# Paced scatters and gathers, down weights in four pieces, gating inside the second attention half and a sixth filler matmul

## The edit

A plain step gets a sixth filler. GpSimd's scatters of the first layer wait for the step of the recurrence (two scatters per 1.2 steps); those of the second layer wait for the number of heads whose probabilities TensorE has transposed, at most six scatters ahead of two per head; the gathers wait for the same counter, one wait in four. The down weights come in four pieces, each as soon as the weights under it are read, the last behind the first slot rows. The first expert turn's transposes and gate product stand among the last operations of half 0. The shared down product stands beside the shared gate product, and VectorE copies it to the tile to which the routed rows are then added. SiLU becomes a tanh and three VectorE operations per four token tiles, in half 1 one sequence behind its attention output; the last such group stays behind half 1.

```diff
-            sp.wait_ge(weights_done, 2 * 128)
-            sp.dma_start(down1[:, :, :], w_down.rearrange("p (k n) -> p k n", n=P)).then_inc(experts_loaded, 16)
+            def load_down(c):
+
+                sp.wait_ge(weights_done, (8 * c + 8) * TOPK1)
+                for k in (10 * c, E1 // 4 + 10 * c):
+                    sp.dma_start(down1[:, k:k + 10, :], w_down[:, k * P:(k + 10) * P].rearrange("p (k n) -> p k n", n=P)) \
+                        .then_inc(experts_loaded, 16)
+
+            for c in range(3):
+                load_down(c)
...
                     load_slots(u, h, u)
+            load_down(3)
...
-                sp.wait_ge(y1_done, g + 1)
+                sp.wait_ge(y1_done, g + 2)
...
+                if n >= 4:
+                    pool.wait_ge(rnn_ready, n * 6 // 5 - 2)
...
+                    if n and k % 2 == 0:
+                        pool.wait_ge(tr_done, (n * TOPK1 + k) // 2 - 3)
...
                     pool.wait_ge(acc1_used, i - 15)
+                    if i % 4 == 2:
+                        pool.wait_ge(tr_done, 2 * (HB * PAIRS + (i - 16) // 4) + 1)
...
+            def gate_y1(m):
+
+                act.wait_ge(acc1_used, m * 32)
+                act.wait_ge(y1_done, m)
+                nc.scalar.activation(th_y.rearrange("p (n d) -> p n d", d=P), xn_tok[:, bass.ds(m * 4 - 4, 4), :],
+                                     ACT.Tanh, scale=0.5).then_inc(y1_silu, 1)
...
+                        elif j == 2 and x and not first:
+                            gate_y1(b - HB)
...
-                for p in (b0 * PAIRS + HB * PAIRS - 2, b0 * PAIRS + HB * PAIRS - 1):
-                    ctx_out(p, True)
+                ctx_out((b0 + HB) * PAIRS - 2, True)
+                if x == 0:
+                    xT_out(0, 0)
+                    nc.scalar.activation(ln_std[:, 0:1], ln_std[:, 0:1], ACT.Silu)
+                ctx_out((b0 + HB) * PAIRS - 1, True)
...
             attend_half(HB, 1)
-            for g in range(NG):
-                act.wait_ge(y1_ready, g + 1)
-                nc.scalar.activation(xn_tok[:, 4 * g:4 * g + 4, :], xn_tok[:, 4 * g:4 * g + 4, :], ACT.Silu) \
-                    .then_inc(y1_silu, 1)
+            gate_y1(NG)
...
-                    keep_warm(1)
+                    keep_warm(2)
...
-                up1(it, 0)
+                if rest:
+                    up1(it, 0)
...
+                turn_ctx(p - 2, p + 1 + x)
+                if x == 0:
+                    pe.wait_ge(qk_ready, p + 1)
+                    turn_slots(0, 0, 0)
+                values(2 * p - 2, p - 1, PAIRS - 1, 0, x, True)
+                values(2 * p - 1, p - 1, PAIRS - 1, 1, x, True)
+                project(p - 2, PAIRS - 2, None)
+                if x == 0:
+                    pe.wait_ge(gate_loaded, 16)
+                    pe.wait_ge(table_loaded, 32)
+                    for h in range(2):
+                        pe.reg_load(next_word[h], words[0:1, h:h + 1])
+                    up1(0, 0)
+                turn_ctx(p - 1, p + 1 + x)
+                project(p - 1, PAIRS - 1, None)
+
+            attend_half(0, 0)
+
+
+            pe.wait_ge(v_ready, HB * PAIRS + 1)
+            pe.wait_ge(ctxT_ready, HB * PAIRS)
+            turn_slots(0, 0, 1)
+            expert_turn(0, 0, False)
+            pe.wait_ge(experts_loaded, 16 * 8)
+            pe.wait_ge(o_evicted, HB)
+            expert_turn(0, 1)
...
+            def shared_down_mm(g):
+
+                pe.wait_ge(shared_ready, g + 1)
+                if g >= 2:
+                    pe.wait_ge(y1_filled, g - 1)
+                for s in range(4):
+                    n = 4 * g + s
+                    last = nc.tensor.matmul(ps_t[g % 2][:, P * s:P * s + P], hsT[0:F1, P * n:P * n + P], sd_w[:, :],
+                                            start=True, stop=True)
+                last.then_inc(shared_y, 1)
+
+            for h in range(2):
+                pe.wait_ge(y_out[h], NBODY + 1)
             for g in range(NG):
                 if g >= 2:
                     pe.wait_ge(shared_ready, g - 1)
                 nc.tensor.matmul(ps_y[0:F1, g % 2, :], sg_w[:, :], xnT[:, 512 * g:512 * g + 512],
                                  start=True, stop=True).then_inc(shared_mm, 1)
+                if g:
+                    shared_down_mm(g - 1)
+            shared_down_mm(NG - 1)
...
+                if k:
+                    dve.wait_ge(acc1_used, m * 32 + t4 * 8 + k)
+                V.scalar_tensor_tensor(out=xn_tok[:, n, :], in0=row, scalar=w8[:, n, k:k + 1],
+                                       in1=xn_tok[:, n, :], op0=ALU.mult, op1=ALU.add).then_inc(acc1_used, 1)
...
+            def output_part(m, k):
+
+                q = bass.ds(m * 4 - 4, 4)
+                th = th_y.rearrange("p (n d) -> p n d", d=P)
                 if k == 0:
-                    V.tensor_scalar(xn_tok[:, n, :], row, w8[:, n, 0:1], None, ALU.mult).then_inc(acc1_used, 1)
+                    dve.wait_ge(y1_silu, m)
+                    V.scalar_tensor_tensor(out=th, in0=th, scalar=1.0, in1=xn_tok[:, q, :],
+                                           op0=ALU.add, op1=ALU.mult).then_inc(y1_part, 1)
+                elif k == 1:
+                    dve.wait_ge(y1_part, m * 2 - 1)
+                    V.tensor_tensor(th, th, att[:, q, :], ALU.mult).then_inc(y1_part, 1)
                 else:
-                    dve.wait_ge(acc1_used, m * 32 + t4 * 8 + k)
-                    V.scalar_tensor_tensor(out=xn_tok[:, n, :], in0=row, scalar=w8[:, n, k:k + 1],
-                                           in1=xn_tok[:, n, :], op0=ALU.mult, op1=ALU.add).then_inc(acc1_used, 1)
+                    dve.wait_ge(y1_part, m * 2)
+                    V.scalar_tensor_tensor(out=x_tok[:, q, :], in0=th, scalar=0.5, in1=x_tok[:, q, :],
+                                           op0=ALU.mult, op1=ALU.add).then_inc(y1_done, 1)
...
+                    if x and not first and 3 <= j <= 5:
+                        output_part(b - HB, j - 3)
...
+            for g in range(NG):
+                dve.wait_ge(shared_y, g + 1)
+                V.tensor_copy(xn_tok[:, 4 * g:4 * g + 4, :], ps_t[g % 2][:, :].rearrange("p (n d) -> p n d", d=P)) \
+                    .then_inc(y1_filled, 1)
+            dve.wait_ge(y1_filled, NG)
+            dve.sem_inc(y1_done, 1)
             attend_half(HB, 1)
-
-            for g in range(NG):
-                q = slice(4 * g, 4 * g + 4)
-                dve.wait_ge(shared_y, g + 1)
-                dve.wait_ge(acc1_used, 32 * g + 32)
-                V.tensor_tensor(xn_tok[:, q, :], xn_tok[:, q, :],
-                                ps_y[:, g % 2, :].rearrange("p (n d) -> p n d", d=P), ALU.add).then_inc(y1_ready, 1)
-            for g in range(NG):
-                q = slice(4 * g, 4 * g + 4)
-                dve.wait_ge(y1_silu, g + 1)
-                chain(V.tensor_tensor(xn_tok[:, q, :], xn_tok[:, q, :], att[:, q, :], ALU.mult))
-                V.tensor_tensor(x_tok[:, q, :], x_tok[:, q, :], xn_tok[:, q, :], ALU.add).then_inc(y1_done, 1)
+            dve.wait_ge(o_evicted, B)
+            for k in range(3):
+                output_part(NG, k)
 
 
 def kernel(**inputs):
```

More of the change, by code:

```diff
@@ L156, in build @@
         hsT = gate1[:, 0:NTOK]
+        th_y = gate1[:, 0:512]
         w_low = under("w_low", 0, [P, 2 * HEADS * HD], F32R)
@@ L284, in build @@
         attn_loaded = sem("attn_loaded")
+        gate_loaded = sem("gate_loaded")
         experts_loaded = sem("experts_loaded")
@@ L328, in build @@
         shared_y = sem("shared_y")
-        y1_ready = sem("y1_ready")
+        y1_filled = sem("y1_filled")
+        y1_part = sem("y1_part")
         y1_silu = sem("y1_silu")
@@ L389, in _ @@
                 sp.dma_start(dst, src).then_inc(attn_loaded, 16)
-            sp.dma_start(gate1[:, :], w_gate).then_inc(experts_loaded, 16)
+            sp.dma_start(gate1[:, :], w_gate).then_inc(gate_loaded, 16)
             sp.wait_ge(table_ready, 2)
@@ L691, in attend, with xT_out @@
                             inputs_high(b + 1, x)
+                        elif j == 2 and x and not first:
+                            gate_y1(b - HB)
+            def xT_out(it, h):
+                act.wait_ge(x_turned[h], it + 1)
+                nc.scalar.copy(slots_xT[:, h, :], ps_rec[h][:, :]).then_inc(xT_ready[h], 1)
             def attend_half(b0, x):
@@ L707, in attend_half @@
                 probs_out((b0 + HB) * HEADS - 1, True)
-                for p in (b0 * PAIRS + HB * PAIRS - 2, b0 * PAIRS + HB * PAIRS - 1):
-                    ctx_out(p, True)
+                ctx_out((b0 + HB) * PAIRS - 2, True)
[3 more added lines that the diff above has]
+                ctx_out((b0 + HB) * PAIRS - 1, True)
             attend_half(0, 0)
             act.sem_inc(y_out[0], 1)
-            def xT_out(it, h):
-                act.wait_ge(x_turned[h], it + 1)
-                nc.scalar.copy(slots_xT[:, h, :], ps_rec[h][:, :]).then_inc(xT_ready[h], 1)
             def silu(it, h):
```

(47 more changed lines are left out.)

## The computation

```python
xn = layernorm(x)
s = recurrence(xn)                      # 256 steps: a gated cell and a small state cell, fused by gates
g = silu(moe(xn))                       # 8 experts, 2 per token, 128 -> 512 -> 128, capacity 640
x = x + s * g
xn = layernorm(x)
s = attention(xn)                       # 16 heads of 64, over the 256 tokens of each sequence
probs = sigmoid(xn @ router_w.T + bias) # 160 experts, the 8 best per token, weights scaled to sum 2.5
routed = sum_e w_e * (silu(xn @ w_gate[e].T) @ w_down[e].T)    # 128 -> 64 -> 128
shared = silu(xn @ w_gate_shared.T) @ w_down_shared.T
x = x + s * silu(routed + shared)
```

## Baseline

| what | value |
|---|---|
| time, median of 3 runs | 1902.0 us (1901.37 to 1907.69) |
| the profiled execution's own time | 1903.91 us |
| its span | 1902.1 us |
| TensorE matmul busy, of the span | 1766.3 us, 93% |
| VectorE, ScalarE, GpSimd busy | 1248.0, 884.8, 711.6 us |
| filler matmuls (line 795) | 656, 198.9 us busy |
| TensorE busy, granted clock, 120 to 190 us | 69.78 of 70 us, 1.00 |
| TensorE busy, granted clock, 620 to 740 us | 116.44 of 120 us, 1.00 |
| records of line 808 (two per step), 120 to 190 and 620 to 740 us | 62, 100 |
| TensorE and VectorE busy, 1700 to 1800 us (half 1) | 99.31, 87.05 of 100 us |
| granted clock, 1260 to 1274 us | 0.85 |

### One profiled run, no edit

The page is one execution under the profiler, slowest core; times in us unless marked ns, Lnnn a source line. Parts: engine busy times, 40 slices in busy tenths (PEclk is TensorE's granted clock), DMA queues, the critical chain, the costliest instruction groups (busy, mean ns, idle before and its releaser), DMA issues.

```text
span 1902.1 us, 49399 instructions
## 1 busy us (share of the span) xinstructions
PE 1766.3 (93%) x14357; PEld 1589.6 (84%) x14358; DVE 1248.0 (66%) x4519; ACT 884.8 (47%) x2900; POOL 711.6 (37%) x774
## 2 busy tenths in 40 slices
PE   4879999999999999567999999989999999999996
PEld 2558899999999777444999999979999799999996
DVE  5355454444445554565888888856666588888887
ACT  2212344444444222330566666645555565666664
POOL 1047000000000887401667777700000277776660
PEclk9879999999999999885999999989999999999998
DMA  9701011111100110030111111146666421111111
GB/s 373 301 33 51 21 39 36 36 39 39 34 27 27 31 32 24 27 147 9 50 46 51 50 51 51 51 159 195 197 198 196 134 52 50 50 48 47 47 47 44
DMA packets 153499, 149.33 MB, mean 79 GB/s; under 512 B 16931, under 2 KB 134374, under 8 KB 153062
## 3 DMA queue, kind: packets, MB, share of 16 engines
q1 hardware_dynamic: 130820, 100.98, 16.2%
q0 software_dynamic: 21760, 46.18, 8.3%
q10 hardware_dynamic: 866, 1.51, 0.3%
HBM read 70.95 MB, written 77.66 MB: 78 GB/s over the span
## 4 chain that ended last, share of the span: by engine, by line
PE 81%; DVE 9%; ACT 4%; issue 3%; DMA 2%; DVEq 0%; SPq 0%; POOL 0%; ACTq 0%; POOLq 0%
PE ps_t L1002 8%; PE ps_y L795 7%; PE ps_up L978 6%; PE ps_y L991 5%; PE ps_y L853 5%; PE ps_up L844 4%; PE ps_up L1102 4%; PE ps_t L1119 4%; PE ps_rec L946 4%; PE ps_rec L808 3%; PE ps_rec L810 3%; PE ps_t L813 3%; PE ps_t L811 3%; PE ps_rec L969 2%; PE ps_t L1020 2%
## 5 line engine op out<-in xcount | busy, mean ns | idle before, releaser
L527 POOL DMA_INDIRECT rows_g<-ys_dram,slot x256 | 245.4, 958 | 368.8 <-DMA ys_dram<-slots_y 267.3
L679 ACT ACTIVATE probs<-ps_up,negmax 128x256 f32<-128x256 f32 x512 | 240.9, 484 | 271.2 <-DVE negmax L1525 271.2
L517 POOL DMA_INDIRECT xs_dram<-xn_tok,slot x256 | 250.1, 977 | 194.4 <-DVE slot L1427 95.2
L1002 PE MATMUL ps_t<-v_sb,probsT 128*128 128x64 f32 x2048 | 258.5, 269 | 1.8 <-DVE ctx_sb L1508 0.6
L1002 PEld LDWEIGHTS ps_t<-v_sb,probsT 128*128 128x128 f32 x2048 | 249.3, 192 | 5.3 <-issue 5.1
L1305 DVE SCALAR_TENSOR_TENSOR mixn<-ps_rec,cols_sb,th_r 128x16 f32<-128x16 f32 x256 | 59.9, 234 | 228.4 <-PE ps_rec L810 128.0
L795 PE MATMUL ps_y<-zeros 128*128 128x512 bf16 x656 | 198.9, 382 | 0.0
L1525 DVE TENSOR_REDUCE negmax<-ps_up 128x2 f32<-128x512 f32 x256 | 164.7, 685 | 30.3 <-PE ps_up L978 30.0
L991 PE MATMUL ps_y<-misc,probs 128*128 128x128 f32 x1024 | 162.2, 281 | 0.7 <-ACT probs L679 0.5
L572 ACT ACTIVATE th_r<-ps_rec 128x16 f32<-128x16 f32 x256 | 46.2, 181 | 209.7 <-PE ps_rec L808 209.7
L799 PEld LDWEIGHTS ps_rec<-gin,misc 128*128 128x128 f32 x514 | 97.8, 190 | 46.4 <-DVE slot_to L1293 13.8
(11 more groups left out here) (244 smaller groups left out, 4504.3 us busy)
## 6 DMA issues: line engine op xcount, KB each, us to landing
xs_dram<-zeros SPq DMA_DIRECT2D x52, 512.0 KB, 13.1
xn_tok<-xs_dram SPq DMA_DIRECT2D x88, 256.0 KB, 2.9
ys_dram<-slots_y SPq DMA_DIRECT2D x84, 256.0 KB, 2.4
slots_x<-xs_dram SPq DMA_DIRECT2D x41, 128.0 KB, 2.1
ys_dram<-slots_y SPq DMA_DIRECT2D x40, 128.0 KB, 1.8
gate<-w_gate SPq DMA_DIRECT2D x1, 5120.0 KB, 19.2
down<-w_down SPq DMA_DIRECT2D x1, 5120.0 KB, 14.9
w_sb<-w POOLq DMA_DIRECT2D x16, 256.0 KB, 4.7
```

What stands on the lines that cost most here:

```text
L517: nc.gpsimd.indirect_dma_start(xs_dram, bass.IndirectOffsetOnAxis(ap=slot[:, n, k:k + 1], axis=0), xn_tok[:, n, :], None).then_inc(scatter ...
L527: nc.gpsimd.indirect_dma_start(rows_g[:, i % 16, :], None, ys_dram, bass.IndirectOffsetOnAxis(ap=slot[:, i // TOPK1, i % TOPK1:i % TOPK1 + ...
L679: nc.scalar.activation(probs[:, a, i, :], ps_s[a][:, T * i:T * i + T], ACT.Exp, bias=negmax[:, a, i:i + 1], accum_out=sums[:, j % 4, i, a: ...
L1002: last = nc.tensor.matmul(ps_ctx[:, P * i + HD * a:P * i + HD * a + HD], probsT[:, a, kc, P * i:P * i + P], v_sb[:, j % 2, kc, HD * a:HD * ...
```

## Expected

TensorE was taken to bound the kernel, its records filling 93% of the span. The terms summed as 1902 + 12 - 15.5 + 10.5 - 17 + 3 = 1895 us, between 1881 and 1908 us; faster 0.56, within 0.3% 0.32, slower 0.12.

## On the chip

Change in run time: +2.3%.

| | before | changed |
|---|---|---|
| time, median | 1903.62 us (8 runs, 1901.37 to 1908.92) | 1948.41 us (8 runs, 1945.17 to 1952.83) |
| span of the profiled execution | 1902.1 us | 1948.9 us |
| ratio to before, 95% interval | | 1.0229 (1.0213 to 1.0245) |

The change makes the kernel 2.3% slower. The page of the changed kernel: TensorE's busy share and granted clock in 40 slices of 48.7 us, then two groups (line, engine, operation, count, busy, mean, idle before).

A forecast was written before the change was run, and what follows sets the result against it.

The forecast's parts named there:

- the worst named case: Slower end of the forecast: filler paid in all 96 steps (+21 us), 21 inner operations at full length (+14 us), 1915 us.
- pacing the scatters: GpSimd's scatters: claimed to move nothing that TensorE waits for, being still done before their half ends; no size given.
- The sixth filler: Recurrence: about +8 us in the first 40 steps, about +4 us in the last 56, sum +12 us.
- The wait for the first slot rows: Between half 0 and the experts: TensorE's 15.4 us wait behind the down weights goes, -15.5 us.
- The shared down product moved to the middle: Shared expert's down product, 7.9 us, moves from the end beside the gate products, with evictions to wait for: +10.5 us.
- The end: After the move, three VectorE operations and one store are left: about 5 us in place of 22, -17 us.
- Half 1: Attention half 1: seven times three VectorE operations enter where VectorE is busy 87%, +3 us.

## Review

### Why the prediction was wrong

The forecast was 1895 us, a gain of 7 us, between 1881 and 1908 us, with 1915 us as the worst named case; measured were 1948.41 us against 1903.62 us before.

**Main cause: the order of two waits in front of GpSimd's scatters.** In attention half 0 every other scatter got a wait for TensorE's progress, placed ahead of the wait for the landing of the scatter two before. With two waits the one written second becomes an operation of its own on GpSimd's queue (124 records in the trace), and when it is the one that ends last, 0.72 us pass from its end to the scatter's start. That landing comes 2.23 us after its scatter's start, in the same instant in which GpSimd gets free from the scatter between (1.26 + 0.95 = 2.21 us). With the added wait ahead the next scatter starts 0.76 us after this instant, without it 0.30 us, so that two scatters take 2.99 us and not 2.53 us. The train of 256 scatters grew from 348.4 to 410.3 us and ended 37 us after half 0 did; the experts' first rows come from what the scatters write, so TensorE stood still for 42.0 us. The runs that show it: with these waits taken out of the changed kernel it took 1903.06 us; with the two waits only exchanged, 1905.72 us (one run, beside 1910.06 us for the kernel before); with waits in their place that had been met before the first scatter, 1946.26 us (one run); with the waits as they were but the landing of the scatter three before in place of two, 1902.82 us; and the kernel before with nothing but these waits added took 1936.42 us, 1.0166 of its time. The cost is neither the pacing nor the down weights in pieces.

**The step that failed** is the sentence that pacing the scatters moves nothing TensorE waits for, since they are still done before their half ends. It gave no number for this and took the wait itself as free. The profile before had the warning: the last scatter started at 1238.2 us, the chain's wait for the slot rows began at 1258.7 us, and 217 of the 256 scatters were already released by the landing of the one two before. A train with 20 us to spare in 348 us had no room for 18% more per pair. It also made this stage's sign wrong: -15.5 us was forecast, +36.5 us came.

The page "DMA: Bandwidth & Descriptors" of the Trainium skill, section "Anatomy of one DMA — SWDGE (gpsimd) path", gives a DMA from GpSimd about 2.0 us plus its bytes over 436 thousand per us. An estimate from it for 64 KB is 2.15 us; this trace has 2.23 us, so it agrees. The same section of the Trainium skill says that a DMA engine does not wait on semaphores and that the issuing sequencer waits before it dispatches. The rows fit this: the time is lost on GpSimd's queue between a landing and the next start (0.76 against 0.30 us), and not in the transfer, which takes 2.23 us from start to landing in both kernels.

**The other terms**, by the start times of the same operations in the traces of before, of the changed kernel and of the changed kernel without these waits.
- The sixth filler: +12 us forecast, +11.2 us in the changed kernel's trace and +8.3 us in the one without the added waits, up to the casts ahead of half 0, routing included. The two kernels differ only behind this stage, so the 3 us between them is spread between executions: over all traces the first scatter of half 0 starts at 889.8 and 888.0 us without the sixth filler and at 897.8 to 901.0 us with it. The size and the reasoning held (a saturated TensorE pays for each filler): from 640 to 740 us TensorE was busy for 96.89 us before and for 99.34 us in the changed kernel, so there the filler in part filled waiting. It was not run by itself. The 62 and 100 records of line 808 in the table of before are 60 and 98 in the trace; no term hangs on the difference.
- The wait for the first slot rows: once the scatters are in time the stage is 9.6 us shorter, not 15.5 us. The term was mis-sized because the whole DMA piece of the chain was taken as TensorE's idle time. From 1260.6 to 1274.0 us TensorE was still busy for 4.19 of 13.4 us with the end of half 0, so that some 9 us could be won. The row is a window of the kernel before (stretch and its length, busy us and count of TensorE, its weight loads, VectorE, ScalarE and GpSimd, then granted clock, DMA share, GB/s):

```profile
1260.60:1274.00 13.40, 4.19 (x32) 3.31 (x30) 3.48 (x10) 1.33 (x3) 0.00 (x0) 0.85 0.93 382
```

- The shared down product moved to the middle: +10.5 us forecast, +10.4 us measured, of which 1.3 us is the new wait for the last rows' eviction.
- The end: -17 us forecast, -17.1 us measured.
- Half 1: +3 us forecast, +5.8 us measured. VectorE came onto the chain there: in a stretch of 330 us of half 1 two of its groups, the score maxima and the adding up of the gathered rows, hold 7.4% and 8.3% of the chain and held 3.1% and 2.2%. How much of it is the three new operations per sequence and how much the third wait in front of every fourth gather was not tried and stays open.

Without the misplaced wait these terms sum to -1.9 us by the traces, and the timed ratio is 0.9982 (0.9967 to 0.9997): the change would have been worth next to nothing even then, since the filler and half 1 eat what the end gives.

### What to carry to other kernels

Before adding a wait to a train of DMAs, look at what each DMA in it waits for now: if it is released by a landing that comes as the issuing engine gets free or later, write the wait that is met last before the new one, or let one more DMA be in flight. The trace tells which wait became an operation of its own: it has a record on the engine's queue, at that wait's line. And compare the train's end with what reads its result, not with its pace: here a train of 348 us had some 20 us of slack, and 0.46 us per pair of scatters was enough to stop TensorE for 42 us.

When a wait on a transfer is to be removed, count the idle time of the engine that waits in that stretch, not the length of the transfer's piece in the chain.

### What the runs showed of the hardware

- The same two waits in front of every other GpSimd scatter cost 0.46 us per pair of scatters or nothing, by their order alone (2.99 against 2.53 us). The one written second has a record of its own on GpSimd's queue, 124 in all; when it ends last, 0.72 us pass from its end to the scatter's start. When the landing releases the scatter itself, 0.27 to 0.30 us of idle time stand before it.
- With the landing of the scatter three before in place of two, 124 waits that were met already left the interval at 1.26 us, and the kernel at 1901.74 us (one run).
- During the 42 us without matmuls the granted clock was 0.53 on average, that is TensorE's lower level, 1.2 GHz, for most of it; in the next 13.3 us it was 0.68, with TensorE busy for 12.45 us (windows of the changed kernel, columns as in the window above):

```profile
1274.50:1316.70 42.20, 0.21 (x2) 0.02 (x1) 0.00 (x0) 0.55 (x2) 24.56 (x26) 0.53 0.16 53
1316.70:1330.00 13.30, 12.45 (x73) 11.75 (x74) 3.64 (x8) 5.26 (x10) 0.00 (x0) 0.68 0.61 197
```

- Behind the hole the same products took 3.9 us longer. From TensorE's first product on slot rows to the first down product the changed kernel took 13.9 us (1316.71 to 1330.61):

```profile
1330.61 1.06 PE L1119 MATMUL ps_t<-down,hidT 128*128 x8
```

  The changed kernel without the added waits, with no hole and a granted clock of 1.00 from 1271.5 to 1285 us, took 10.0 us for them (1271.58 to 1281.58):

```profile
1271.58 0.60 PE L1077 MATMUL ps_rec<-misc,xn_tok 128*128 128x128 f32 x4
...
1281.58 1.06 PE L1117 MATMUL ps_t<-down,hidT 128*128 x8
```
